# Deeper lookahead in two stages of a graph and mixture-of-experts layer: eight PSUM banks and a new DVE order at the end, the first expert layer two tiles ahead

**Profile.** The page is one execution under the profiler, slowest core; times in us unless marked ns, Lnnn a source line. Parts: engine busy times, 40 slices in busy tenths (PEclk is TensorE's granted clock), DMA queues, the critical chain, the costliest instruction groups (busy, mean ns, idle before and its releaser), DMA issues. The chain is left out here.

```text
span 1036.9 us, 22415 instructions
## 1 busy us (share of the span) xinstructions
PE 870.5 (84%) x5064; PEld 710.5 (69%) x5064; DVE 584.9 (56%) x1863; ACT 666.0 (64%) x1857; POOL 540.6 (52%) x575
## 2 busy tenths in 40 slices
PE   2956688987999999999899996649999999998552
PEld 1745466865788667777677776639898988886431
DVE  5889957996787867676543336742232222221554
ACT  1728579999787888898899864425555554544320
POOL 1547657737777777771677762214545444442000
PEclk9977889999899999999999996559999999999997
DMA  8533323313333333331335767433333333333531
GB/s 261 195 115 94 88 77 103 93 40 104 104 103 103 106 105 106 105 103 33 90 105 169 237 209 251 155 112 91 100 101 103 98 106 95 102 97 111 176 104 44
DMA packets 72783, 121.63 MB, mean 117 GB/s; under 512 B 12933, under 2 KB 50963, under 8 KB 72659
## 3 DMA queue, kind: packets, MB, share of 16 engines
q0 software_dynamic: 26208, 71.60, 22.3%
q1 hardware_dynamic: 43499, 45.39, 14.3%
q10 hardware_dynamic: 2952, 3.20, 1.0%
HBM read 98.73 MB, written 21.42 MB: 116 GB/s over the span
## 5 line engine op out<-in xcount | busy, mean ns | idle before, releaser
L331 POOL DMA_INDIRECT w_all<-h_table,w_all x393 | 386.0, 982 | 181.5 <-issue 107.5
L867 PE MATMUL bank<-w_all,spread 128*128 x1268 | 325.5, 398 | 35.0 <-ACT spread L404 20.9
L867 PEld LDWEIGHTS bank<-w_all,spread 128*128 128x128 f32 x1268 | 237.0, 196 | 100.2 <-issue 71.4
L404 ACT ACTIVATE spread<-spread,w_all 128x128 f32<-128x128 f32 x634 | 274.4, 480 | 0.7 <-ACT spread L401 0.5
L401 ACT ACTIVATE spread<-node_numbers,w_all 128x128 f32 x634 | 216.3, 389 | 61.0 <-PE bank L867 43.5
L593 DVE TENSOR_TENSOR nodes<-nodes,bank 128x256 f32 x317 | 132.3, 417 | 110.3 <-PE bank L867 86.6
L1088 ACT ACTIVATE tile_work<-bank,b_columns 128x128 f32<-128x128 f32 x256 | 73.1, 367 | 126.7 <-PE bank L1186 126.7
L1186 PEld LDWEIGHTS bank<-tile_work,w_now 128*128 128x128 f32 x1024 | 126.2, 194 | 3.2
L1186 PE MATMUL bank<-tile_work,w_now 128*128 128x128 f32 x1024 | 126.4, 277 | 0.0
L1035 POOL DMA_INDIRECT expert_out<-tile_work,put_row x64 | 62.5, 977 | 120.6 <-DVE tile_work L1377 120.6
L1199 PE MATMUL bank<-w_all,tile_work 128*128 x512 | 123.2, 384 | 1.4 <-ACT tile_work L1088 0.6
(11 more groups left out here) (211 smaller groups left out, 928.7 us busy)
## 6 DMA issues: line engine op xcount, KB each, us to landing
w_all<-in_L_ffn_w_dram SPq DMA_DIRECT2D x32, 512.0 KB, 5.2
b_now<-in_L_ffn_b_dram SPq DMA_DIRECT2D x64, 128.0 KB, 2.9
h_table<-w_all SPq DMA_DIRECT2D x25, 256.0 KB, 2.1
w_all<-h_table,w_all POOLq DMA_INDIRECT x393
w_all<-expert_out SPq DMA_DIRECT2D x24, 256.0 KB, 2.9
z_rows<-normed_nodes POOLq DMA_DIRECT2D x25, 128.0 KB, 5.0
out_dram<-w_all SPq DMA_DIRECT2D x24, 128.0 KB, 1.7
nodes<-in_x_dram SPq DMA_DIRECT2D x4, 640.0 KB, 16.1
```

Source lines behind the costliest of these rows:

```text
L331: G.indirect_dma_start(m.fetched[:, g_all % RING, h, :], None, m.h_table, bass.IndirectOffsetOnAxis(ap=index[:, k % 2, g, h:h + 1], axis=0 ...
L404: A.activation(to(h), to(h), ACT.Relu, scale=field(2, h), bias=field(1, h)).then_inc(s["spread_made"], 1)
L867: last = T.matmul(pair_tile[J % 3], spread[:, J % RSP, h, :], m.fetched[:, bass.ds(at, 1), h, :].rearrange("p a d -> p (a d)"), start=(h = ...
```

**Old kernel.**

| what | before |
|---|---|
| median of 3 runs | 1036.46 us |
| profiled execution | 1039.07 us, its span 1036.9 us |
| granted TensorE clock, whole span | 0.929 |
| 760 to 800 us (expert loop): TensorE busy, clock | 39.74 of 40 us, 1.00 |
| 985 to 1000 us (last stage): PE, DVE, ACT busy | 8.28, 8.76, 4.86 of 15 us |
| the same stretch: clock, share of the DMA engines, rate | 1.00, 0.46, 140 GB/s |
| 1000 to 1037 us: clock | 0.81 |
| first output of the expert loop starts | 700.33 us |
| last add of the expert loop (DVE L1377) starts | 950.17 us |
| first add_up starts, first three DVE statistics start | 956.18 us; 958.33, 960.82 and 962.51 us |
| last DVE operation ends (start 1026.24, 0.48 long) | 1026.72 us |
| output in the chain of waits, 8 matmuls 256 wide | 1.73 us |
| load of expert rows 256 KB, store of output 128 KB | 2.9 us and 1.7 us from issue to landing |

**Task.**

```python
xn = _layernorm(x)
x = x + gnn(xn, src, dst, edge_weight, ...) + linear_attention(xn, ...)
z = _layernorm(x)
# ffn: 16 experts, top 2 of them for each node
topk_vals, topk_idx = jax.lax.top_k(z @ gate_w + gate_b, 2)
topk_w = jax.nn.softmax(topk_vals)
h = relu(z @ w1[e] + b1[e])              # 256 -> 512
expert_out = h @ w2[e] + b2[e]           # 512 -> 256
y = z + sum(topk_w * expert_out)         # over the two chosen experts
x = x + (y - mean(y)) / sqrt(var(y) + 1e-5) * gamma + beta
```

**Modification.**

- The last stage uses eight banks (banks 2 to 7, then 0 and 1) where it used six.
- DVE's work on a tile in that stage is cut in five parts with a semaphore each. In step t it now does the statistics of tile t, the centring of t - 1, the aggregation of t, the reciprocal of t - 2 and the last operation of t - 3. Before it did statistics and aggregation of t and then reciprocal, centring and last operation of t - 3, with three waits for the operation just before.
- In the expert loop TensorE does hidden two tiles and enter three tiles ahead of output; GpSimd issues its takes one tile earlier; DVE's and ACT's programs follow. The wait for w2 stands behind the third hidden.

```diff
--- before.py
+++ after.py
@@ -908,7 +908,8 @@
 ZR = 4
 BETA_FIRST = 8
 LOADS_AHEAD = 12
-SUMS = 6
+SUMS = 8
+AHEAD = 2
 W2_FIRST = 12
 
 
@@ -955,12 +956,12 @@
                  "both_ready rank_psum seen_ready rowcode_ready b1_psum b1_ready counts expert_column expert_psum experts_ready "
                  "tilehot_ready slots_psum take_ready put_ready gap_ready gap_exp share_ready "
                  "tile_psum tile_ready w1_staged hT_psum hT_ready y_psum y_ready beta_added "
-                 "diagonal_ready sum_psum cb_var cb_rooted centred result tail_out")
+                 "diagonal_ready sum_psum cb_stats cb_var cb_rstd cb_rooted centred result tail_out")
         s = {n: ph.sem(n) for n in names.split()}
         taken, put, b2_in = ph.sems("z_taken", ZR), ph.sems("y_put", ZR), ph.sems("b2_in", 2)
         landed, stored = ph.sems("sums_landed", NT), ph.sems("out_stored", 4)
         b_t, b_l, b_r, b_slot, b_b, b_n = m.bank[0:2], m.bank[2], m.bank[3], m.bank[5], m.bank[6], m.bank[7]
-        b_zT, b_hT, b_y, b_sum = m.bank[0:2], m.bank[4:6], m.bank[6:8], m.bank[2:8]
+        b_zT, b_hT, b_y, b_sum = m.bank[0:2], m.bank[4:6], m.bank[6:8], m.bank[2:8] + m.bank[0:2]
         both_out = m.expert_out[0:2 * NT * P, :].rearrange("(r n) d -> n r d", r=2)
         block = ctx.enter_context(nc.Block())
 
@@ -1024,13 +1025,13 @@
                 G.indirect_dma_start(z[:, j % ZR, :], None, m.z_rows,
                                      bass.IndirectOffsetOnAxis(ap=take_i[:, j:j + 1], axis=0)).then_inc(taken[j % ZR], 16)
 
-            for j in range(ZR - 1):
+            for j in range(ZR):
                 take(j)
             pool.wait_ge(s["put_ready"], 1)
             pool.nop(nofuse=True)
             for j in range(MT):
-                if j + ZR - 1 < MT:
-                    take(j + ZR - 1)
+                if j + ZR < MT:
+                    take(j + ZR)
                 pool.wait_ge(s["y_ready"], j + 1)
                 G.indirect_dma_start(m.expert_out, bass.IndirectOffsetOnAxis(ap=put_i[:, j:j + 1], axis=0),
                                      y[:, j % ZR, :], None).then_inc(put[j % ZR], 16)
@@ -1093,9 +1094,11 @@
             act.wait_ge(s["slots_psum"], 1)
             stage_w1(0)
             stage_w1(1)
+            relu(0)
+            stage_w1(2)
             act.wait_ge(s["gap_ready"], 1)
             A.activation(ex2[:, :], share[:, :, 1], ACT.Exp).then_inc(s["gap_exp"], 1)
-            for j in range(MT):
+            for j in range(1, MT):
                 relu(j)
                 if j + 2 < MT:
                     stage_w1(j + 2)
@@ -1204,14 +1207,16 @@
             pe.wait_ge(s["experts_ready"], 1)
             pe.wait_ge(s["b1_ready"], 1)
             enter(0)
-            enter(1)
-            hidden(0)
-            pe.wait_ge(s["w2_in"], 16 * NE)
+            for j in range(AHEAD):
+                enter(j + 1)
+                hidden(j)
             for j in range(MT):
-                if j + 1 < MT:
-                    hidden(j + 1)
-                if j + 2 < MT:
-                    enter(j + 2)
+                if j + AHEAD < MT:
+                    hidden(j + AHEAD)
+                if j + AHEAD + 1 < MT:
+                    enter(j + AHEAD + 1)
+                if j == 0:
+                    pe.wait_ge(s["w2_in"], 16 * NE)
                 output(j)
 
             def seed(t):
@@ -1358,15 +1363,15 @@
                 wait(dve, s["hT_psum"], j - 1)
                 V.tensor_copy(zT[:, j % 2, :], b_zT[j % 2][:, 0:D]).then_inc(s["tile_ready"], 1)
 
-            enter(0)
-            enter(1)
+            for j in range(AHEAD + 1):
+                enter(j)
             dve.wait_ge(s["gap_exp"], 1)
             c.link(V.tensor_scalar(share[:, :, 0], ex2[:, :], 1.0, None, ALU.add))
             c.link(V.reciprocal(share[:, :, 0], share[:, :, 0]))
             V.tensor_tensor(share[:, :, 1], ex2[:, :], share[:, :, 0], ALU.mult).then_inc(s["share_ready"], 1)
             for j in range(MT):
-                if j + 2 < MT:
-                    enter(j + 2)
+                if j + AHEAD + 1 < MT:
+                    enter(j + AHEAD + 1)
                 t = j - BETA_FIRST
                 if 0 <= t < NT:
                     V.tensor_tensor(m.Y[:, t, :], m.Y[:, t, :], beta[:, :], ALU.add).then_inc(s["beta_added"], 1)
@@ -1378,28 +1383,42 @@
 
             def stats(t):
                 dve.wait_ge(s["sum_psum"], t + 1)
-                c.link(V.bn_stats(st6[:, t, :], b_sum[t % SUMS][:, 0:D]))
+                V.bn_stats(st6[:, t, :], b_sum[t % SUMS][:, 0:D]).then_inc(s["cb_stats"], 1)
+
+            def aggregate(t):
+                dve.wait_ge(s["cb_stats"], t + 1)
                 V.bn_aggr(mv[:, t, :], st6[:, t, :]).then_inc(s["cb_var"], 1)
 
-            def finish(t):
+            def invert(t):
                 dve.wait_ge(s["cb_rooted"], t + 1)
-                c.link(V.reciprocal(crt[:, t:t + 1], crt[:, t:t + 1]))
+                V.reciprocal(crt[:, t:t + 1], crt[:, t:t + 1]).then_inc(s["cb_rstd"], 1)
+
+            def centre(t):
+                dve.wait_ge(s["cb_var"], t + 1)
                 wait(dve, s["result"], t - 3)
                 V.scalar_tensor_tensor(cy[:, t % 4, :], b_sum[t % SUMS][:, 0:D], mv[:, t, 0:1], gamma[:, :], ALU.subtract,
                                        ALU.mult).then_inc(s["centred"], 1)
+
+            def finish(t):
                 dve.wait_ge(s["centred"], t + 1)
+                dve.wait_ge(s["cb_rstd"], t + 1)
                 if t >= 4:
                     dve.wait_ge(stored[t % 4], 16 * (t // 4))
                 V.scalar_tensor_tensor(co[:, t % 4, :], cy[:, t % 4, :], crt[:, t:t + 1], m.Y[:, t, :],
                                        ALU.mult, ALU.add).then_inc(s["result"], 1)
 
             dve.wait_ge(s["beta_added"], NT)
-            for t in range(NT):
-                stats(t)
+            for t in range(NT + 3):
+                if t < NT:
+                    stats(t)
+                if 1 <= t <= NT:
+                    centre(t - 1)
+                if t < NT:
+                    aggregate(t)
+                if 2 <= t <= NT + 1:
+                    invert(t - 2)
                 if t >= 3:
                     finish(t - 3)
-            for t in range(NT - 3, NT):
-                finish(t)
 
 
 class Memory:
```

**Estimate beforehand.** DVE was taken to bound the last stage at 1.40 us a tile: 22 steps and 2.3 us of tail end it at about 997 instead of 1026.7 us, 30 us less, expert loop 0; 1007 us, range 1002 to 1013.

**Effect.** The kernel now needs 2.4% less time.

The kernel after took 1009.94 us (median of 4 runs, 1009.80 to 1016.97), the kernel before 1036.87 us beside it (4 runs, 1034.14 to 1038.97). The ratio is 0.9759, 95% interval 0.9719 to 0.9800: faster by 26.9 us.

What follows compares the result with a forecast made beforehand.

Steps and rivals of the forecast that it cites:

- That the ring opens: Last stage: with eight banks and centring one tile behind the statistics, seeds stop waiting in a ring 2.87 us apart.
- The pace: Last stage: DVE's new order takes 1.3 to 1.45 us a tile, 1.40 taken, against 1.64 before.
- The bound from TensorE: Last stage: six 256-wide matmuls a tile, at eight in 1.73 us, take about 1.30 us.
- DVE's neighbours: Last stage: independent neighbouring DVE operations overlap by about 0.08 us, dependent ones start 0.03 us late.
- The sum of the stage: Last stage: 22 steps of 1.40 us from about 963.8 us, plus 2.3 us of tail; 30 us less.
- The expert loop: Expert loop: take and enter both move one tile, the gather wait stays; 0, at most 2 us either way.
- The strongest way to a slower kernel: ScalarE delays w1's staging 0.6 us a tile; full DMA holds last stage at 2.87 us: 1075 us; chance of slower 0.01.

**Why the prediction was right.**

The forecast was 1007 us in a range of 1002 to 1013; measured were 1009.94 us (the kernel before beside it 1036.87) and, in a second series, 1009.16 us (1035.64).

**Main cause.** The last stage ran in a ring of TensorE and DVE, 2.87 us a tile: the seed (TensorE's first matmul) of tile t + 2 needed a bank that DVE centred only after the statistics of tile t - 1. Centring one tile behind the statistics, where it had been three, opens the ring. With six banks kept and only DVE's order changed, and the expert loop as before, the kernel took 1004.89 us against 1036.83, and seeds were 1.29 us apart: the entire gain. Eight banks with the old order took 1013.88, and both together, again with the old expert loop, 1004.97. So either change opens the ring, which is worth 23 us; the other 9 us of the new order (7.6 us by the last stages of the two traces) come from a faster DVE, of which more below.

**That the ring opens** held. The forecast gave the credit to eight banks and the order together. Here it was less sharp than the runs: either is enough. With the old order and six banks the centring that a seed waits for comes in DVE's step t - 1. The new order moves it to step t - 3, two more banks in the old order to step t - 3 as well, both to t - 5. Two steps are enough, and the second two bought nothing (1004.97 against 1004.89 us). The Trainium skill, Perfetto Trace Analysis, section Matmul Optimizations, asks to "Ensure all 8 PSUM banks are being leveraged". By that rule alone the banks are the part to change; here they gave 23 of 32 us with the old order and nothing on top of the new one.

**The pace.** Forecast were 1.3 to 1.45 us a tile for DVE, and 1.40 was taken, which makes DVE the bound; measured was 1.30, with TensorE as the bound. The bound from TensorE, six 256-wide matmuls at the rate of eight in 1.73 us, was exact: PE is busy 24.00 of 24 us in the last stage of the kernel with only that stage changed. DVE alone does 1.24 us a tile, once TensorE is ahead of it: below its forecast range. So this term was sized 0.1 us too slow, about 2 us over 22 tiles, and named the wrong engine.

**DVE's neighbours.** That dependent neighbours cost something was right. With eight banks and the old order DVE took 1.65 us a tile; with the new order 1.24 and in effect TensorE's 1.30. The busy times of the five operations are the same within 0.02 us each. Right behind the statistics of its own tile (0.42 us long) the aggregation started 0.46 us after their start; the centring of another tile starts 0.35 us after the start of statistics 0.43 us long. From the start of the centring to the next operation it was 0.52 us where that one needed its result, and 0.38 us where not. The third pair tells the wait from the data: in the old order the centring waited for the reciprocal just ahead, of which it reads nothing, and started 0.16 us after the start of it (0.13 us long); in the new order the operation behind a reciprocal waits only for an earlier one and starts 0.05 us after that start. So in each of these three places the wait for the operation just ahead costs about 0.1 us, and with waits for earlier operations alone each starts before the one ahead has ended. Three such waits are 0.36 of the 0.41 us between 1.65 and 1.24. The Trainium skill, VectorE: DVE Perf Modes, section The DRAIN you can't avoid, reports that a row of copies takes as long with a semaphore after each as with one after the last. Both orders here set a semaphore after every operation, so these runs don't test that; what they price is the wait of the very next operation for it.

**The sum of the stage.** Forecast 30 us less, measured 30.6 (83.6 to 53.0). That it fits so closely is in part luck. Two errors offset each other: the pace, 2 us better, and a wait of 2.0 us late in the stage, for a store that has to free DVE's output buffer. (From the last statistics to DVE's end were 3.0 us, where the forecast had 3.7, the last step included.) The forecast had no term for the store. Its wait shows in all five traces with the 1.30 us pace (1.8 to 2.2 us), and is 0.3 us at 1.65 us a tile. It is always for the first store behind the last load, which took 6.7 us to land in the profiled run of the whole change. DVE has four output buffers, so at 1.30 us a tile only 4.8 us lie between the issue of a store (990.59 us) and the operation that needs its buffer (995.36).

**The expert loop.** Forecast: nothing, at most 2 us either way, because a take moves by the same one tile as the enter that needs it. The loop's lookahead alone measured 1037.94 against 1036.83 us, and on top of the new last stage 1009.16 against 1008.08: 1.1 us more each time (2 us each time by the ratios), with intervals that allow none. It brought no gain, as forecast. Traces show two small differences. The first output starts 9.6 to 9.8 us after the first transpose, where it was 7.0 to 7.8; about 2.0 us of that, one hidden layer (1.8) and one transpose (0.2), are work that is only moved, and what is left is no more than the scatter. And three outputs in a row at the end make the last bias add wait for its row (1.4 to 1.6 us of idle time of DVE, but 1.3 us it would have waited for TensorE: the add comes 1.80 to 2.01 us after the one before, where it was 1.72). The profiled loops two tiles ahead were 260.8, 264.3 and 267.2 us long, the others 257.6 to 260.6. TensorE's waits for the gather were 5.4, 7.2 and 10.6 us in them, 3.2 to 6.2 in the others; that they are longer because of the lookahead was not shown, but they did not get shorter. Whether the loop or the noise of the runs separates 1009.9 from 1007 stays open.

**The strongest way to a slower kernel**, ScalarE late with w1 and the DMA engines holding the stage at 2.87 us, did not come about. TensorE never waited for staged weights in the steady loop. The DMA engines were 0.78 busy at 243 GB/s over the steady part. From 980 to 990 us they were in fact full (0.99, 316 GB/s), yet TensorE was busy 10.00 of these 10 us: the loads were far enough ahead.

**What to carry to other kernels.**

When two engines pass buffers in turn, write down in which step the buffer that is waited for comes free, and count the steps between it and the work in flight. Moving the freeing operation two steps earlier in the consumer's order opened the ring here as well as two more buffers did, and costs none. Then place operations of different tiles beside each other on the consumer: that made DVE's step 1.24 instead of 1.65 us, and only then was TensorE the bound. When the step gets shorter, count the output buffers again: four of them gave a store 4.8 us, and one store needed 6.7. Where lookahead of a stage is raised together with the fetch that feeds it, and the fetch is still released by the same event, don't expect its wait to shrink: it was 5.4 to 10.6 us here, against 3.2 to 6.2.

**What was not expected of the hardware.**

- Stores of 128 KB landed in 3.1 us (median) instead of 1.7, once loads and stores together ran at some 250 GB/s. The store that DVE waited for, the first one behind the last load, is another matter: it took 6.5 to 6.8 us in the five traces at 1.30 us a tile, but the same store was the slowest in the kernel before as well (5.0 us, with the DMA engines 0.19 busy from 1000 to 1008 us) and with eight banks and the old order (6.2 us). So full DMA engines alone do not explain it; why it is slow was not found out.
- The first tiles of the stage ran at a low granted clock, after TensorE had been idle for 4.0 us: 0.50 (1.2 GHz) from 964 to 968 us and 0.52 to 970, with TensorE busy without a gap from 964.88 us on; then 1.00 (2.4 GHz). At the low clock 2.49 us passed from the first statistics to the second, in before as in after; the next took 1.69 and 1.58 us.
- The same kernel gave medians of 1004.97 and 1008.08 us on two chips, while the kernel before gave 1036.83 and 1035.64. A difference of 3 us between medians of different chips says nothing here; the ratios to the kernel before, 0.9731 and 0.9732, agree.
